# Engine orders, PSUM banks and the start of the last three weight loads in a two-layer attention kernel

## The diff under test

No computation is added or left out. Four things are different. The PSUM banks of all phases are dealt out anew. The order of the operations within each engine's program, and with it the waits, is another; for instance, self-attention now projects its values and queries of tile 0, then the keys of both tiles, and computes two score tiles before the queries of tile 1; one half of the cross-attention keys (half 0) is projected in `l0`, the other (half 1) behind the transposes of `sa`'s first norm. GpSimd's `last_beta` and residual rows stand at other places. And SyncE now waits for `l0.xnT_full` of tile 1 before it asks for `wo_ca`, `w1` and `w2`. Here is the core of the diff; ScalarE's program and the feed-forward orders are changed in the same manner.

```diff
-    "sa": {"q": (0, 1), "k": (4, 0), "v": (6, 0),
-           "scores": {(0, 0): (4, 2), (0, 1): (4, 6), (1, 0): (2, 6), (1, 1): (4, 2)}, "acc": ((1, 0), (2, 1)),
-           "out": (0, 5), "xnT": ((0, 4), (4, 5))},
...
+    "sa": {"q": (2, 4), "k": (1, 2), "v": (6, 5),
+           "scores": {(0, 0): (0, 4), (0, 1): (2, 6), (1, 0): (0, 2), (1, 1): (2, 6)}, "acc": ((6, 5), (7, 1)),
+           "out": (4, 5), "xnT": ((4, 1), (4, 5))},
...
+LATE_LOADS = ("wo_ca", "w1", "w2")
...
             for name, to, dram in loads:
+                if name == LATE_LOADS[0]:
+                    sp.wait_ge(*l0.xnT_full.at(1))
                 sp.dma_start(to, dram).then_inc(loaded[name], 16)
...
-            pe.wait_ge(*l0.acc_turned.at(1, 1))
-            project_v(ca, 1)
+            project_out(l0, 0, 0)
+            attend(l0, 1, 1, 1, first=True)
+            pe.wait_ge(*l0.exp_done.at(1, 0, 1))
+            attend(l0, 1, 0, 1)
+            attend(l0, 1, 1, 0, first=True)
+            pe.wait_ge(*l0.exp_done.at(1, 0, 0))
+            attend(l0, 1, 0, 0)
             pe.wait_ge(*l0.xn_done.at(0))
             turn_norm(l0, 0)
+            project_v(ca, 1)
             pe.wait_ge(*l0.ctxT_out.at(1, 1))
             project_out(l0, 1, 1, first=True)
             pe.wait_ge(*l0.ctxT_out.at(1, 0))
...
             pe.wait_ge(loaded["sa_in"], 16)
             pe.wait_ge(*l0.xT_out_1.at(0))
             pe.wait_ge(*l0.xT_out_0.at(0))
-            project_tile(sa, "k", 0)
-            pe.wait_ge(*ca.v_out.at(1))
+            project_v(sa, 0)
             project_tile(sa, "q", 0)
-            project_v(sa, 0)
             pe.wait_ge(*l0.xn_done.at(1))
             turn_norm(l0, 1)
+            project_tile(sa, "k", 0)
+            pe.wait_ge(*l0.xT_out_1.at(1))
+            pe.wait_ge(*l0.xT_out_0.at(1))
+            project_tile(sa, "k", 1)
             pe.wait_ge(*sa.k_out.at(0))
-            pe.wait_ge(*sa.q_out.at(0))
             scores(sa, 0, 0)
-            pe.wait_ge(*l0.xT_out_0.at(1))
-            pe.wait_ge(*l0.xT_out_1.at(1))
-            project_tile(sa, "k", 1)
+            pe.wait_ge(*sa.v_out.at(0))
+            scores(sa, 0, 1)
+            pe.wait_ge(*sa.exp_done.at(0, 0, 1))
             project_tile(sa, "q", 1)
-            pe.wait_ge(*sa.k_out.at(1))
-            scores(sa, 0, 1)
             project_v(sa, 1)
             pe.wait_ge(*sa.q_out.at(1))
+            pe.wait_ge(*sa.exp_done.at(0, 0, 0))
+            scores(sa, 1, 0)
+            pe.wait_ge(*sa.clip_done.at(0, 0, 0))
             pe.wait_ge(*sa.exp_done.at(0, 1, 1))
-            scores(sa, 1, 0)
+            attend(sa, 0, 0, 0, first=True)
+            pe.wait_ge(*sa.clip_done.at(0, 1, 0))
             pe.wait_ge(*sa.v_out.at(1))
+            attend(sa, 0, 1, 0)
             attend(sa, 0, 0, 1, first=True)
             pe.wait_ge(*sa.clip_done.at(0, 1, 1))
             attend(sa, 0, 1, 1)
-            attend(sa, 0, 0, 0, first=True)
-            pe.wait_ge(*sa.clip_done.at(0, 1, 0))
-            attend(sa, 0, 1, 0)
+            pe.wait_ge(*sa.exp_done.at(1, 0, 1))
+            pe.wait_ge(*sa.acc_turned.at(0, 0))
+            scores(sa, 1, 1)
             pe.wait_ge(*sa.exp_done.at(1, 0, 0))
-            scores(sa, 1, 1)
-            pe.wait_ge(*sa.acc_turned.at(0, 0))
             project_v(ca, 0)
             pe.wait_ge(loaded["wo_sa"], 16)
-            pe.wait_ge(*sa.out_seeded.at(0))
+            pe.wait_ge(*sa.ctxT_out.at(0, 0))
+            project_out(sa, 0, 0, first=True)
             pe.wait_ge(*sa.ctxT_out.at(0, 1))
-            project_out(sa, 0, 1, first=True)
-            pe.wait_ge(*sa.ctxT_out.at(0, 0))
-            project_out(sa, 0, 0)
-            pe.wait_ge(*sa.exp_done.at(1, 1, 0))
-            project_half(ca, "k", 0)
+            project_out(sa, 0, 1)
             pe.wait_ge(*sa.exp_done.at(1, 1, 1))
+            pe.wait_ge(*sa.clip_done.at(1, 0, 0))
             attend(sa, 1, 0, 0, first=True)
+            pe.wait_ge(*sa.clip_done.at(1, 1, 1))
+            attend(sa, 1, 1, 1, first=True)
+            attend(sa, 1, 0, 1)
             pe.wait_ge(*sa.clip_done.at(1, 1, 0))
             attend(sa, 1, 1, 0)
-            pe.wait_ge(*ca.v_out.at(0))
-            attend(sa, 1, 0, 1, first=True)
-            pe.wait_ge(*sa.clip_done.at(1, 1, 1))
-            attend(sa, 1, 1, 1)
             pe.wait_ge(*sa.xn_done.at(0))
             turn_norm(sa, 0)
+            project_half(ca, "k", 1)
             pe.wait_ge(loaded["wq_ca"], 16)
+            pe.wait_ge(*sa.xT_out_1.at(0))
             pe.wait_ge(*sa.xT_out_0.at(0))
-            pe.wait_ge(*sa.xT_out_1.at(0))
             project_tile(ca, "q", 0)
+            pe.wait_ge(*sa.ctxT_out.at(1, 1))
+            project_out(sa, 1, 1, first=True)
             pe.wait_ge(*sa.ctxT_out.at(1, 0))
-            project_out(sa, 1, 0, first=True)
-            pe.wait_ge(*sa.ctxT_out.at(1, 1))
-            project_out(sa, 1, 1)
+            project_out(sa, 1, 0)
+            pe.wait_ge(*ca.k_out.at(1))
             pe.wait_ge(*ca.q_out.at(0))
             scores(ca, 0, 0)
             pe.wait_ge(*sa.xn_done.at(1))
@@ -487,31 +492,33 @@
             pe.wait_ge(*sa.xT_out_0.at(1))
             pe.wait_ge(*sa.xT_out_1.at(1))
             project_tile(ca, "q", 1)
+            pe.wait_ge(*ca.clip_done.at(0, 0, 1))
             attend(ca, 0, 0, 1, first=True)
             pe.wait_ge(*ca.clip_done.at(0, 0, 0))
             attend(ca, 0, 0, 0, first=True)
+            pe.wait_ge(*ca.exp_done.at(0, 1, 0))
+            pe.wait_ge(*ca.q_out.at(1))
+            scores(ca, 1, 1)
             pe.wait_ge(*ca.clip_done.at(0, 1, 0))
             attend(ca, 0, 1, 0)
-            pe.wait_ge(*ca.exp_done.at(0, 1, 1))
-            pe.wait_ge(*ca.q_out.at(1))
-            scores(ca, 1, 1)
             pe.wait_ge(*ca.clip_done.at(0, 1, 1))
             attend(ca, 0, 1, 1)
+            pe.wait_ge(*ca.exp_done.at(1, 1, 0))
+            pe.wait_ge(*ca.acc_turned.at(0, 1))
+            scores(ca, 1, 0)
             pe.wait_ge(loaded["wo_ca"], 16)
-            pe.wait_ge(*ca.out_seeded.at(0))
-            pe.wait_ge(*ca.ctxT_out.at(0, 0))
-            project_out(ca, 0, 0, first=True)
-            pe.wait_ge(*ca.acc_turned.at(0, 1))
+            pe.wait_ge(*ca.ctxT_out.at(0, 1))
+            project_out(ca, 0, 1, first=True)
+            project_out(ca, 0, 0)
             pe.wait_ge(*ca.exp_done.at(1, 1, 1))
-            scores(ca, 1, 0)
-            pe.wait_ge(*ca.ctxT_out.at(0, 1))
-            project_out(ca, 0, 1)
             pe.wait_ge(*ca.clip_done.at(1, 1, 0))
             attend(ca, 1, 1, 0, first=True)
             pe.wait_ge(*ca.exp_done.at(1, 0, 0))
+            pe.wait_ge(*ca.clip_done.at(1, 1, 1))
             attend(ca, 1, 1, 1, first=True)
             pe.wait_ge(*ca.clip_done.at(1, 0, 0))
             attend(ca, 1, 0, 0)
+            pe.wait_ge(*ca.exp_done.at(1, 0, 1))
             pe.wait_ge(*ca.xn_done.at(0))
             turn_norm(ca, 0)
             pe.wait_ge(*ca.clip_done.at(1, 0, 1))
...
             row_max(0, 0, 1)
+            dve.wait_ge(*l0.max_full[0].at(0, 1))
+            row_max(0, 1, 0)
             dve.wait_ge(*l0.max_full[1].at(0, 1))
             row_max(0, 1, 1)
-            row_max(0, 1, 0)
             dve.wait_ge(max_ready, 1)
-            dve.wait_ge(*l0.max_done.at(0, 1, 0))
+            dve.wait_ge(*l0.max_done.at(0, 1, 1))
             neg_high_half(0)
...
             mean_var(1, 1, sa.mv_done)
             dve.wait_ge(*sa.rstd_done.at(1))
             norm_rows(sa, 1)
+            dve.wait_ge(*sa.xnT_full.at(1))
+            norm_columns(sa, 1)
             dve.wait_ge(*ca.exp_done.at(0, 0, 1))
             clip(ca, 0, 0, 1)
-            dve.wait_ge(*sa.xnT_full.at(1))
-            norm_columns(sa, 1)
             dve.wait_ge(*ca.exp_done.at(0, 0, 0))
             clip(ca, 0, 0, 0)
+            dve.wait_ge(*ca.q_full.at(1))
+            evac_q_tile(ca, 1)
             dve.wait_ge(*ca.exp_done.at(0, 1, 0))
             clip(ca, 0, 1, 0)
-            dve.wait_ge(*ca.q_full.at(1))
-            evac_q_tile(ca, 1)
             dve.wait_ge(*ca.exp_done.at(0, 1, 1))
             clip(ca, 0, 1, 1)
...
             scale_rows(l0, 1)
             pool.wait_ge(*l0.xg_done.at(0))
             shift_rows(l0, 0)
-            pool.wait_ge(*l0.xg_done.at(1))
-            shift_rows(l0, 1)
+            last_beta()
             pool.wait_ge(*sa.mv_done.at(0))
             root(0, sa.rstd_done)
+            shift_rows(l0, 1)
             pool.wait_ge(*sa.mv_done.at(1))
             root(1, sa.rstd_done)
-            last_beta()
+            scale_rows(sa, 0)
             pool.wait_ge(*sa.xn_done.at(1))
             scale_rows(sa, 1)
-            scale_rows(sa, 0)
-            pool.wait_ge(*sa.xg_done.at(0))
+            pool.wait_ge(*sa.xg_done.at(1))
+            shift_rows(sa, 1)
             shift_rows(sa, 0)
-            shift_rows(sa, 1)
             pool.wait_ge(*ca.mv_done.at(0))
```

(213 more changed lines are left out.)

137 lines of the change are left out of this document (53 added, 84 removed).

## What the kernel has to compute

```python
x = l0(v=ctx, k=ctx, q=x)                # softmax(QK^T/4) V Wo + bo + q, then layer norm, all with biases
a = mha(x, x, x, sa_wq, sa_wk, sa_wv, sa_wo, mask)      # e = exp(clip(scores, -50, 50)); masked queries give 0
x = layer_norm(x + a, g1, be1)
a = mha(x, ctx, ctx, ca_wq, ca_wk, ca_wv, ca_wo)        # same, no mask
x = layer_norm(x + a, g2, be2)
ff = gelu(x @ w1 + b1) @ w2 + b2                        # 256 -> 1024 -> 256
x = layer_norm(x + ff, g3, be3)
```

## Baseline

| | before |
|---|---|
| median of 3 runs | 88.48 us (88.47 to 88.64) |
| the profiled execution, its own time | 88.68 us |
| its span on the slowest core | 86.9 us (the cores 86.1 to 86.9) |
| TensorE matmuls busy | 75.8 us, 87% of the span |
| VectorE, ScalarE, GpSimd busy | 50.0, 42.5, 20.7 us |
| chain that ended last | TensorE 57%, VectorE 16%, issue 9%, DMA 7%, ScalarE 3%, GpSimd 2% |
| one tile's scores; one half of the cross-attention keys' projection | 1.15 us; 1.1 us of matmuls |
| DMA | 7.88 MB, nearly all landed by 30 us |

### One profiled run, no edit

How to read it: one execution, slowest core, us unless ns; L and a number is a source line. 1 busy time by engine, 2 the same in 40 slices (tenths; PEclk the granted TensorE clock), 3 DMA queues, 4 the chain that set the end, 5 groups by cost and what they waited for, 6 DMA issues and landing times.

```text
span 86.9 us, 2116 instructions; the slowest of 8 cores (86.1 to 86.9 us)
## 1 busy us (share of the span) xinstructions
PE 75.8 (87%) x901; PEld 56.7 (65%) x901; DVE 50.0 (58%) x123; ACT 42.5 (49%) x74; POOL 20.7 (24%) x35
## 2 busy tenths in 40 slices
PE   3968968998999999999999969599997999999910
PEld 1335636674886869796778846467654999899800
DVE  1030589998008594607699697699997822170070
ACT  6002033217798822386969220892989351743400
POOL 6900000500000203910000400994026326020020
PEclk9999999999999999999999999999999999999998
DMA  0989999889998000000000000000000000001001
GB/s 1 306 162 331 343 352 270 182 174 290 354 370 317 8 0 4 0 8 0 0 8 0 0 0 8 0 0 0 4 8 0 0 0 0 0 8 60 0 0 60
DMA packets 2457, 7.88 MB, mean 91 GB/s; under 512 B 272, under 2 KB 528, under 8 KB 2064
## 3 DMA queue, kind: packets, MB, share of 16 engines
q1 hardware_dynamic: 2448, 7.75, 29.6%
HBM read 7.48 MB, written 0.26 MB: 89 GB/s over the span
## 4 chain that ended last, share of the span: by engine, by line
PE 57%; DVE 16%; issue 9%; DMA 7%; ACT 3%; POOL 2%; SPq 1%; POOLq 1%; DVEq 0%
PE ps L248 55%; DMA qk<-in_qk 7%; DVE rneg L778 7%; DVE probs L796 3%; ACT probs L583 2%; PE ps L251 2%; POOL rstd L1099 2%; DVE xn L825 1%; DVE acc L799 1%; DVE stats L819 1%; SPq L239 1%; POOLq L162 1%; DVE out_rows L838 1%; ACT l_kT L589 1%; ACT sa_normT L607 1%
## 5 line engine op out<-in xcount | busy, mean ns | idle before, releaser
L583 ACT ACTIVATE probs<-ps 128x1024 f32<-128x1024 f32 x24 | 23.6, 1026 | 8.7 <-PE ps L248 8.7
L1099 POOL TENSOR_TENSOR rstd<-mv,neg_half 128x1 f32<-128x1 f32 x8 | 5.1, 635 | 49.2 <-DVE mv L822 49.2
L796 DVE TENSOR_SCALAR probs<-probs 128x1024 f32<-128x1024 f32 x16 | 11.4, 728 | 4.1 <-ACT probs L583 4.1
L778 DVE TENSOR_REDUCE rneg<-ps 128x4 f32<-128x1024 f32 x8 | 9.4, 1219 | 1.0 <-PE ps L248 1.0
L248 PEld LDWEIGHTS ps<-ca_normT,w 128*128 128x128 f32 x64 | 8.4, 191 | 0.7 <-issue 0.2
L799 DVE STREAM_TRANSPOSE acc<-ps 128x256 f32<-128x256 f32 x12 | 5.2, 437 | 6.1 <-PE ps L248 6.0
L248 PE MATMUL ps<-ca_normT,w 128*128 128x128 f32 x64 | 8.7, 277 | 0.0
L819 DVE BATCH_NORM_STATS2 stats<-ps 128x6 f32<-128x256 f32 x8 | 3.5, 433 | 8.7 <-PE ps L248 8.7
L248 PE MATMUL ps<-w,hidden 128*128 128x256 f32 x32 | 8.4, 380 | 0.0
L612 ACT ACTIVATE hidden<-ps,wo_pack 128x128 f32<-128x128 f32 x16 | 5.5, 369 | 5.3 <-PE ps L248 5.2
L248 PEld LDWEIGHTS ps<-w,hidden 128*128 128x128 f32 x32 | 5.4, 191 | 0.4
(11 more groups left out here) (96 smaller groups left out, 126.8 us busy)
## 6 DMA issues: line engine op xcount, KB each, us to landing
w<-in_L_xattn_w SPq DMA_DIRECT2D x2, 1024.0 KB, 19.1
rows<-in_rows SPq DMA_DIRECT2D x1, 1152.0 KB, 15.6
sa_in<-in_sa_in SPq DMA_DIRECT2D x1, 768.0 KB, 9.1
ca_kv<-in_ca_kv SPq DMA_DIRECT2D x1, 512.0 KB, 10.2
xq_pack<-in_xq SPq DMA_DIRECT2D x1, 386.0 KB, 3.7
ck<-in_ck SPq DMA_DIRECT2D x1, 384.0 KB, 5.6
wo_pack<-in_wo_l SPq DMA_DIRECT2D x1, 266.5 KB, 7.1
qk<-in_qk SPq DMA_DIRECT2D x1, 256.0 KB, 6.4
```

The lines of the kernel that those rows point to most:

```text
L583: nc.scalar.activation(probs[2 * t + kt][:, 2 * p:2 * p + 2, :], ps[:, at:at + 2, :], ACT.Exp, scale=SCALE).then_inc(*ph.exp_done.next(t, ...
L778: nc.vector.tensor_reduce(rneg[:, t, half, 2 * p:2 * p + 2, :], ps[:, at:at + 2, :].rearrange("p j (e n) -> p j e n", e=EO), AX.X, ALU.max ...
L796: nc.vector.tensor_scalar(at, at, CLIP_LO, CLIP_HI, ALU.max, ALU.min).then_inc(*ph.clip_done.next(t, kt, p))
L1099: nc.gpsimd.tensor_tensor(rstd[:, t:t + 1], mv[:, t, 1:2], neg_half[:, t:t + 1], ALU.pow).then_inc(*rstd_done.next(t))
```

## Timing with the edit

Slower: a run takes 1.3% more time than it did.

The changed kernel is slower: 89.72 us, median of 4 runs (89.63 to 89.83), against 88.52 us for the kernel before in the same comparison (88.47 to 88.64). The ratio is 1.0134, interval 1.0116 to 1.0153. The profiled execution took 89.64 us and its slowest core 87.8 us (before: 88.68 and 86.9).

A forecast was written before the change was run, and what follows sets the result against it. TensorE was taken to set the time from first projection to feed-forward block, so only idle time could be won. Terms -0.6 - 0.2 + 0.2 + 0.3 = -0.3 us, perhaps another 0.1, gave 88.1 us, range 87.3 to 88.9.

The forecast's parts named there:

- a gain of 0.1 us: Beyond the summed terms: perhaps another 0.1 us won from an earlier row maximum.
- Minus 0.6 us at self-attention's first norm: Half the cross-attention key projection (1.1 us) between transposes and query projection fills TensorE's 0.64 us wait: minus 0.6 us.
- The 0.89 us wait in front of the second transposes: Self-attention: this wait stays, since the same 1.15 us of scores still must cover moments, root and row norm.
- GpSimd beside VectorE: The two engines slow each other: a root took 0.89 us beside a VectorE clip, 0.55 us without one.
- the 0.2 us term: Column norm moved ahead of the first cross-attention clip releases the second query projection earlier: minus 0.2 us.
- Plus 0.2 us for turn_norm ahead of project_v: First layer: turn_norm now comes before project_v instead of behind it and may wait: plus 0.2 us.
- plus 0.3 us for scores (1, 0): Cross-attention: scores (1, 0) waits for an accumulator's transpose with no output projection between: plus 0.3 us, partly given back.
- The way to the other side, a later first exponential: Self-attention's first exponential starts about 1 us later, attends wait for clips, 0.6 us is lost again: near 88.9 us.
- The late weights cost nothing: Three late weights, over 2 MB in a queue idle after 30 us, are first read past 60 us; nothing waits.
- The feed-forward block is dense before and after: Feed-forward block: dense both before and after the change; no term in the sum.

## Afterwards

### Why the prediction was wrong

The prediction was 88.1 us, in 87.3 to 88.9 us; measured were 89.72 us against 88.52 us, slower and outside the range.

**What it did not see, the main cause.** It put the start of the first layer, l0, at nothing but a gain of 0.1 us, and this step failed. A copy that TensorE waits for now stands behind a load that is late on some cores; of the parts of the loss that the runs show, this is the largest. The changed ScalarE program waits for the load `first_rows`, a row of biases, and seeds a PSUM bank from it, ahead of its copy of the second half of l0's keys. That load took 6.4 to 9.8 us from issue to landing, by core and execution, and on most cores it landed before the copy was due, but not on all. Where it landed 8.9 us or more after its issue, TensorE's wait for the key copy was 1.48 us or longer instead of 0.66, and the metric is the slowest of eight cores. With the copy ahead of the load, in the kernel before, landings of 9.1 us and of 9.3 us (the latter with only the three late weight loads held back) left the wait at 0.66 us.

In the changed kernel the slowest core came to the scores behind that copy at 12.66 us and not at 12.00: 0.66 of the 0.9 us between the spans. In that one execution two cores were late, one through the copy (12.62 us), the other through the landing of its own queries' and keys' weights (12.66 us), so it shows the mechanism and not its price. In each of three further traced executions with the new order (the kernel before with only this order, the changed kernel, and the changed kernel with all loads at the start), the slowest core was one where the key copy came late, with a wait of 1.48 to 1.61 us. Had it waited 0.66 us, the slowest core would have come to those scores 0.46, 0.27 and 0.82 us earlier, an estimate from the starts of the same scores on the other cores.

The whole times agree in direction. All of this was run on a second chip, where the kernel before took 88.93 us (22 runs, 88.61 to 89.27) and the changed kernel 89.45 us (8 runs, 89.15 to 90.27). With the copy alone put back ahead of the seeding, the changed kernel took 88.99 us (four runs, 88.96 to 89.01, in an earlier session); with two GELUs moved as well, which are worth 0.15 us, 89.00 us (10 runs, 88.89 to 89.32 but for one of 89.98) beside those 89.45 us. So the copy's place is worth about 0.3 us there, and what is left of the loss is the later phases below. With the seeding alone put ahead of the copy, the kernel before took 88.74 and 89.07 us against 88.58, which its own spread covers. On the first chip the loss was 1.2 us, and no run there takes the copy's share apart; that its place costs time is shown, how much of the 1.2 us it was is not. Why the loss was larger on the first chip stays open: how often a late landing strikes, of this load or of the first operands, would do it, but that was not counted.

The trace before held what was needed to see it. Its core 6 had `first_rows` landed at 11.7 us, while its copy ran at 10.60. With the wait ahead, the seed of 0.38 us and the copy would have followed, and the scores started about 0.7 us later than the slowest core's 12.00. Only core 7 had been read closely, and there the load took 6.4 us, the shortest of the eight.

**"Minus 0.6 us at self-attention's first norm": the step failed in size.** The prediction filled a 0.64 us wait in front of the query projection with a half of the cross-attention key projection. The wait did vanish, as said. But that half projection had been standing between the output projection and the products with the values, where it covered moments, root and row norm. TensorE now waits 0.48 us for the normalised rows instead. Counted from l0's second scores, the changed kernel was 0.25 us late at self-attention's first product with the values and 0.12 us early at that query projection: the stretch gained 0.37 us and not 0.6. Filler that is moved is not filler that is won. The 0.89 us wait in front of the second transposes stayed, as said: it is 0.81 us.

**GpSimd beside VectorE: the contention was real, the gain was not there.** The prediction took 0.2 us off for a column norm moved ahead of a clip. The root in front of the first transposes takes 0.89 us again, since a clip again runs beside it: it ends 0.40 us behind the clip's end both times (48.72 to 49.12 us before, 49.60 to 50.00 after). The Trainium skill, "SBUF — State Buffer", section "SBUF: two separate sides", calls the port pair that GpSimd shares with VectorE an exclusive lock: a GpSimd operation and a VectorE operation of the kinds that need the pair do not share it, and the one that comes second is blocked for the whole instruction of the first. The trace agrees as far as it goes: a root alone is 0.55 us, and one that a clip was ahead of finishes only after that clip. The earlier column norm moved the wait in front of the second query projection from 0.17 us for VectorE's half to 0.19 us for ScalarE's half, so the 0.2 us term was nil.

**"Plus 0.2 us for turn_norm ahead of project_v, plus 0.3 us for scores (1, 0)": about right.** By self-attention's first product with the values the changed kernel was 0.25 us late (core 0); 0.19 us of waiting for the turned context and 0.21 us for the second tile's normalised rows are new in l0, and a wait of 0.20 us for an exponential is gone. In cross-attention scores (1, 0) waited 0.66 us for the accumulator, but the stretch from sa's second transposes to the first matmul of the feed-forward block grew by only 0.25 us. Putting TensorE's and VectorE's old order of pair 0 back there alone didn't undo it: the waits went to the products with the values (0.37 and 0.24 us for clips), and the whole behind l0's start grew by another 0.19 us.

**The way to the other side, a later first exponential:** self-attention's first exponential did begin 1.4 us later (26.57 instead of 25.14 us from l0's second scores), but the first products with the values did not wait for clips. This was not what made the kernel slower.

**"The late weights cost nothing": right.** The kernel before with only those loads held back took 88.58 and 88.60 us against 88.58.

**"The feed-forward block is dense before and after": not quite.** It lost 0.17 us. ScalarE's seed of the second output bank waits for GpSimd's residual rows, and two GELUs stood behind it, one of which frees a bank for up(1, 2). The kernel before had them behind the seed too, but gave up(1, 2) a bank that no GELU of the first tile reads; so it is with the new banks that TensorE has to wait for them. With these two put ahead, 0.15 us came back (70.95 instead of 71.10 us from l0's second scores to the last matmul).

In all, the new orders and banks are 0.27 us longer behind l0's start: a gain of 0.15 us up to sa's second norm, a loss of 0.25 us in cross-attention, which no run took apart further, and 0.17 us in the feed-forward block.

### What to carry to other kernels

In a program with fixed orders, each wait for a load also delays all that stands behind it on its engine. Before such a wait is moved ahead of critical work, read that load's landing on every core: the time is the worst core's, not the median's. And when independent work is moved into a gap, look at the gap that it leaves.

### What the runs showed that was not expected

- One load of 256 KB, fifth in its queue, took 6.4 to 9.8 us to land across nine traced executions of eight cores, with 7.4 to 7.9 us on 49 of the 72. On the second chip the changed kernel's runs without a slowed core spread over 89.15 to 90.27 us, and those with the copy first over 88.89 to 89.32 us but for one; which late load stood behind each of them was not traced.
- In one execution the copy's wait reached 2.46 us (the load had taken 9.8 us). TensorE's granted clock fell to 0.50 behind it, the 1.2 GHz level, for about 6 us, the 16 matmuls behind the wait took 2.09 us instead of 1.15, and the core ended at 91.0 us against 86.7 to 87.5 on the others. Waits of 1.48 to 1.66 us did not bring the clock down.
- Once the first operands are in, the cores of an execution run the same 71 us within 0.06 us of each other, but for that one, so that differences of 0.15 us can be read from one profile, while the whole time needs many runs.
